# Attention with latent keys and a feed-forward layer: a whole head's values in one block over four column quarters

### What is the reference?

```python
c_q  = x @ W_DQ + b_DQ;  c_kv = x @ W_DKV + b_DKV          # 128 -> 32
q = concat(c_q @ W_UQ + b_UQ, c_q @ W_QR + b_QR)           # 8 heads, 128 + 32
k = concat(c_kv @ W_UK + b_UK, x @ W_KR + b_KR)            # W_KR shared by the heads
v = c_kv @ W_UV + b_UV
o = softmax(q @ k.T / sqrt(160)) @ v
x = layernorm(x + o @ W_O + b_O)
x = layernorm(x + (silu(x @ wg.T) * (x @ wu.T)) @ wd.T)    # weights int32 / 127, 384 hidden
```

### What was edited?

The values of a head are contracted in one block, at the first step of the next head: 16 key tiles over four column quarters, each with its own partial result on 32 partitions, and as a fifth round the sums of the head's four steps, each folded by GpSimd to 128x256 and multiplied by 32 columns of ones into the other half of `ctx_ps`. `wvo` is laid out four times along the partitions, so that the projection adds the quarters; the sums have a matmul of their own against a column of 1/32. The output bias, the values' bias included, is now made once by nine matmuls at steps 1 and 2 and added to the residual by GpSimd. There are more buffers for `p_f` and `p_fold`, GpSimd's copy of the later heads' queries goes to ScalarE, and in the second step of a head the pieces come ahead of the scores.

```diff
-    VG = 3
+    VG = P // R                                  # 4
-    NP = 6
+    NP, NF = 8, 8
# GpSimd
-            for g in range(NG - 2):
-                add_halves(g)
-                if g % 2:
-                    fold(g)
-                if queries_in(g) is not None:
-                    queries_hi(queries_in(g))
+            for g in range(NG - 2):
+                add_halves(g)
+                fold(g)
+                if g == STEPS:
+                    biased_rows()
# ScalarE
+                if hd >= Q_EARLY:
+                    nc.scalar.copy(q_hl[0:FEAT, head_cols(hd)], query_ps(hd)[0:FEAT, :]).then_inc(qhi_late, 1)
...
-                if s == 0 and hd:
+                if s == 1 and hd:
                     context(hd - 1)
-                if s == 2 and hd:
-                    sums(hd - 1)
# TensorE: output weights, of each head
-                    last = nc.tensor.matmul(ctx_ps[0:CR, h * D:(h + 1) * D], uv2_sb[:, hd, :], wo_sb[:, hd, :],
-                                            start=True, stop=True)
+                    for q in range(VG):
+                        last = nc.tensor.matmul(ctx_ps[q * R:(q + 1) * R, h * D:(h + 1) * D], uv_sb[:, hd, :], wo_sb[:, hd, :],
+                                                start=True, stop=True, skip_group_check=True)
+            def output_bias(parts):
+                for n in parts:
+                    weights = bv_sb[:, n:n + 1] if n < HEADS else ones[:, 0:1]
+                    row = wo_sb[:, n, :] if n < HEADS else bo_sb
+                    last = nc.tensor.matmul(bias_out, weights.to_broadcast([P, P]), row,
+                                            start=(n == 0), stop=(n == HEADS), skip_group_check=True)
# TensorE: the block
+            def sum_of(g):
+                s = STEP[g][1]
+                return nc.tensor.matmul(sums_ps(STEP[g][0])[s * R:(s + 1) * R, :], ones[:, :], p_fold[g % NF][:, :],
+                                        start=True, stop=True, skip_group_check=True)
+            def contract(hd):
+                if hd:
+                    pe.wait_ge(ctx_ok, hd)
+                pe.wait_ge(pf_ok, (hd + 1) * STEPS)
+                for s in range(STEPS):
+                    for a in range(A):
+                        last = keys_times_values(hd * STEPS + s, a)
+                last.then_inc(pv_ok, 1)
+                pe.wait_ge(fold_ok, (hd + 1) * STEPS)
+                for s in range(STEPS):
+                    last = sum_of(hd * STEPS + s)
+                last.then_inc(ones_ok, 1)
# TensorE: projection
                 for t in range(TT):
-                    nc.tensor.matmul(outp(hd, t), ctx_sb[:, hd, t * P:(t + 1) * P], wvo[:, hd, :],
+                    nc.tensor.matmul(outp(hd, t)[:, 0:D], ctx_sb[:, hd, t * P:(t + 1) * P], wvo[:, hd, :],
+                                     start=True, stop=True)
+                if hd == HEADS - 1:
+                    pe.wait_ge(sum_out, 1)
+                for t in range(TT):
+                    nc.tensor.matmul(outp(hd, t)[:, D:OC], ctx_sb[:, hd, T + t * P:T + (t + 1) * P], per_row[:, :],
                                      start=True, stop=True).then_inc(outp_ok, 1)
# TensorE: the loop over g
+                if g == 1:
+                    pe.wait_ge(wvo_ok, 2)
+                    output_bias(range(5))
+                if first:                         # s == 1
+                    for n in pieces_at[g]:
+                        piece(n)
                 if g and g + 1 < NG:
                     scores(g + 1)
...
-                if g % 2:
-                    contract(g)
+                if g == 2:
+                    output_bias(range(5, HEADS + 1))
+                if not first:
+                    for n in pieces_at[g][PRE[3] if g == 0 else 0:]:
+                        piece(n)
                 if s == PROJECT_STEP and hd > 1:
...
                     project_context(hd - 2)
+                if s == PROJECT_STEP and hd:
...
+                    contract(hd - 1)
-            last_sums()
+            pe.wait_ge(added, (HEADS - 2) * TT)
+            project_context(HEADS - 2)
+            last_contract()
             project_context(HEADS - 1)
```

More of the change, by code:

```diff
@@ L14, with attention_ffn @@
 CORES = 8
-def attention_ffn(nc, x, xT, latw, qw, wqr, vw, bo, ffw, out):
+def attention_ffn(nc, x, xT, latw, qw, wqr, vw, ffw, out):
     P = 128
@@ L45, in attention_ffn @@
     HT = H // P
-    VG = 3
-    SUM = VG * R
-    CR = SUM + 1
+    VG = P // R
     OC = D + 1
@@ L52, in attention_ffn @@
     EPS = 1e-5
-    NP = 6
-    ADDS, SLOTS = 6, 2
+    NP, NF = 8, 8
     WARM_START, WARM_ROW, WARM_NORM = 11, 1, 11
@@ L103, in attention_ffn @@
         resid = sb("resid", [P, TT, D])
-        bo_sb = sb("bo_sb", [P, D])
         latw_sb = sb("latw_sb", list(latw.shape))
@@ L109, in attention_ffn @@
         vw_sb = sb("vw_sb", list(vw.shape))
-        uv2_sb, wo_sb = views(vw_sb, (HEADS, CR), (HEADS, D))
+        uv_sb, bv_sb, wo_sb, bo_sb = views(vw_sb, (HEADS, R), (HEADS,), (HEADS, D), (D,))
         wint = sb("wint", [P, 2 * H + HT * D], I32)
@@ L127, in attention_ffn @@
         vals = sb("vals", [P, KT, R])
-        ones = sb("ones", [P, 1])
+        ones = sb("ones", [P, R])
+        per_row = sb("per_row", [P, 1])
         cq = sb("cq", [RB, T])
@@ L140, in attention_ffn @@
         q_hm = sb("q_hm", [FEAT + 1, HEADS * T], F32R)
-        wvo = sb("wvo", [CR, HEADS, OC])
+        wvo = sb("wvo", [P, HEADS, D])
+        bias_sb = sb("bias_sb", [P, D])
         mx_part = sb("mx_part", [P, TILES, NC])
@@ L148, in attention_ffn @@
         p_half = [sb(f"p_half{n}", [P, 2 * T]) for n in range(4)]
-        p_fold = [sb(f"p_fold{n}", [P, T]) for n in range(2)]
-        ctx_sb = sb("ctx_sb", [CR, HEADS, T])
+        p_fold = [sb(f"p_fold{n}", [P, T]) for n in range(NF)]
+        ctx_sb = sb("ctx_sb", [P, HEADS, 2 * T])
         rden = sb("rden", [P, TILES])
@@ L181, in attention_ffn @@
             sem(n) for n in ("q_ps", "qhh_ok", "qhi_ok", "qlo_ok", "qhm_ok", "qhm_pool"))
-        wqr_ok = sem("wqr_ok")
+        wqr_ok, qhi_late = sem("wqr_ok"), sem("qhi_late")
         wvo_ps, wvo_ok = sem("wvo_ps"), sem("wvo_ok")
@@ L190, in attention_ffn @@
             sem(n) for n in ("half_ok", "fold_ok", "last_half", "last_fold", "ones_ok", "sum_out"))
+        bias_ps, bias_ok, bias_sum = sem("bias_ps"), sem("bias_ok"), sem("bias_sum")
         ctx_ok, outp_ok, den_ok, added = sem("ctx_ok"), sem("outp_ok"), sem("den_ok"), sem("added")
@@ L229, in outp, with sums_ps @@
             return bank(t)[:, 0:OC] if hd == HEADS - 1 else misc[:, t * 2 * P:t * 2 * P + OC]
+        def sums_ps(hd):
+            return bank(5)[:, 0:T] if hd == HEADS - 1 else ctx_ps[:, T:2 * T]
+        bias_out = ctx_ps[:, 0:D]
         CONST_ALL = 4
@@ L241, in _ @@
             sp.dma_start(wint[:, :], ffw).then_inc(in_ffn, 16)
-            sp.dma_start(bo_sb[:, :], bo.partition_broadcast(P)).then_inc(in_res, 16)
             sp.wait_ge(cqhi_ok, 1)
@@ L272, in keys_lo, with biased_rows @@
                                         ALU.subtract).then_inc(klo_ok, 1)
+            def biased_rows():
+                pool.wait_ge(in_res, 16)
+                pool.wait_ge(bias_ok, 1)
+                nc.gpsimd.tensor_tensor(resid[:, :, :], resid[:, :, :],
+                                        bias_sb[:, :].unsqueeze(1).to_broadcast([P, TT, D]), ALU.add).then_inc(resid_ok, 1)
             def queries_hi(hd):
@@ L309, in _ @@
                 queries_main(hd)
-            pool.wait_ge(in_res, 32)
-            nc.gpsimd.tensor_tensor(resid[:, :, :], resid[:, :, :],
-                                    bo_sb[:, :].unsqueeze(1).to_broadcast([P, TT, D]), ALU.add).then_inc(resid_ok, 1)
             def add_halves(g):
-                if g >= 4:
-                    pool.wait_ge(ones_ok, (g - 4) // 2 + 1)
                 pool.wait_ge(pf_ok, g + 1)
@@ L327, in fold @@
                 pool.wait_ge(half_ok, g + 1)
-                nc.gpsimd.tensor_tensor(p_fold[(g // 2) % 2][:, :], p_half[g % 4][:, 0:T], p_half[g % 4][:, T:2 * T],
+                if g >= NF:
+                    pool.wait_ge(ones_ok, (g - NF) // STEPS + 1)
+                nc.gpsimd.tensor_tensor(p_fold[g % NF][:, :], p_half[g % 4][:, 0:T], p_half[g % 4][:, T:2 * T],
                                         ALU.add).then_inc(fold_ok, 1)
@@ L384, in output_weights @@
                 act.wait_ge(wvo_ps, n + 1)
-                nc.scalar.copy(wvo[:, n * HEADS // 2:(n + 1) * HEADS // 2, 0:D],
-                               ctx_ps[0:CR, :].rearrange("p (h d) -> p h d", h=HEADS // 2)).then_inc(wvo_ok, 1)
+                nc.scalar.copy(wvo[:, n * HEADS // 2:(n + 1) * HEADS // 2, :],
+                               ctx_ps[:, :].rearrange("p (h d) -> p h d", h=HEADS // 2)).then_inc(wvo_ok, 1)
             def shift_row(hd):
@@ L393, in context, with last_context @@
             def context(hd):
[L395 to L401, removed]
+                act.wait_ge(ones_ok, hd + 1)
```

(99 more changed lines are left out.)

1 line of the change is left out of this document (removed).

### Where does the old version spend its time?

The page is one execution under the profiler, slowest core; times in us unless marked ns, Lnnn a source line. Parts: engine busy times, 40 slices in busy tenths (PEclk is TensorE's granted clock), DMA queues, the critical chain, the costliest instruction groups (busy, mean ns, idle before and its releaser), DMA issues.

```text
span 111.6 us, 2289 instructions; the slowest of 8 cores (110.3 to 111.6 us)
## 1 busy us (share of the span) xinstructions
PE 103.4 (93%) x847; PEld 71.5 (64%) x847; DVE 68.1 (61%) x159; ACT 56.3 (50%) x88; POOL 66.6 (60%) x77
## 2 busy tenths in 40 slices
PE   6989999999999999999999999999999999986920
PEld 2344457875957768594967768596676886542920
DVE  5203789479498484897698496767827014755442
ACT  3245493763456474365457456545735855921400
POOL 2028359549897766767679875967667697002020
PEclk9999999999999999999999999999999999999995
DMA  2899810010000000000000000000000000000001
GB/s 61 157 343 297 286 36 0 5 32 0 0 0 6 0 0 0 9 0 3 3 0 0 6 0 0 0 6 0 0 6 0 0 0 0 6 0 0 0 3 47
DMA packets 2095, 3.66 MB, mean 33 GB/s; under 512 B 257, under 2 KB 1123, under 8 KB 2084
## 3 DMA queue, kind: packets, MB, share of 16 engines
q1 hardware_dynamic: 1896, 3.21, 9.4%
q10 hardware_dynamic: 188, 0.30, 1.3%
HBM read 3.14 MB, written 0.13 MB: 29 GB/s over the span
## 4 chain that ended last, share of the span: by engine, by line
PE 79%; issue 7%; DMA 5%; DVE 4%; POOLq 1%; POOL 1%; SPq 0%; ACT 0%; DVEq 0%
PE score L708 16%; PE mscore L676 15%; PE ctx_ps L722 14%; PE score L709 14%; PE ctx_ps L717 7%; DMA xT_sb<-in_xT 5%; PE score L629 3%; PE misc L768 3%; DVE mx_part L446 2%; PE ctx_ps L650 2%; PE misc L636 2%; PE misc L683 1%; PE score L643 1%; POOLq L82 1%; POOL rstd L341 1%
## 5 line engine op out<-in xcount | busy, mean ns | idle before, releaser
L446 DVE TENSOR_REDUCE mx_part<-mscore 128x1 f32<-128x512 f32 x64 | 41.1, 684 | 18.5 <-PE mscore L676 18.1
L322 POOL TENSOR_TENSOR p_half<-p_f 128x512 f32<-128x512 f32 x30 | 39.7, 1324 | 15.0 <-ACT p_f L414 10.8
L414 ACT ACTIVATE p_f<-score 128x1024 f32<-128x1024 f32 x32 | 32.8, 1026 | 16.6 <-PE score L709 16.6
L708 PE MATMUL score<-q_hl,k_hi 128*128 128x256 f32 x128 | 34.0, 297 | 0.0
L709 PE MATMUL score<-q_hm,k_lo 65*128 65x256 f32 x128 | 32.2, 283 | 0.0
L708 PEld LDWEIGHTS score<-q_hl,k_hi 128*128 128x128 f32 x128 | 24.3, 190 | 3.7 <-issue 2.5
L709 PEld LDWEIGHTS score<-q_hm,k_lo 65*128 65x128 f32 x128 | 24.3, 190 | 0.4
L676 PE MATMUL mscore<-k_hi,q_hh 128*128 128x512 f32 x64 | 23.6, 427 | 0.5
L717 PE MATMUL ctx_ps<-p_f,vals 128*32 128x256 f32 x256 | 24.1, 384 | 0.0
L722 PE MATMUL ctx_ps<-p_half,ones 128*1 128x256 f32 x64 | 16.4, 378 | 0.0
L676 PEld LDWEIGHTS mscore<-k_hi,q_hh 128*128 128x128 f32 x64 | 10.9, 190 | 5.5 <-issue 4.4
(11 more groups left out here) (109 smaller groups left out, 106.8 us busy)
## 6 DMA issues: line engine op xcount, KB each, us to landing
xT_sb<-in_xT SPq DMA_DIRECT2D x4, 256.0 KB, 6.5
vw_sb<-in_vw SPq DMA_DIRECT2D x1, 900.0 KB, 9.1
wint<-in_ffw SPq DMA_DIRECT2D x1, 576.0 KB, 11.2
qw_sb<-in_qw ACTq DMA_DIRECT2D x1, 264.0 KB, 3.2
resid<-in_x SPq DMA_DIRECT2D x1, 128.0 KB, 9.7
out<-resid SPq DMA_DIRECT2D x2, 64.0 KB, 1.6
wq_parts<-wq_lo SPq DMA_DIRECT2D x1, 82.5 KB
latw_sb<-in_latw SPq DMA_DIRECT2D x1, 81.5 KB, 3.0
```

What stands on the lines that cost most here:

```text
L322: nc.gpsimd.tensor_tensor(p_half[g % 4][:, :], p_f[g % NP][:, 0:2 * T], p_f[g % NP][:, 2 * T:4 * T], ALU.add).then_inc(half_ok, 1)
L414: nc.scalar.activation(p_f[g % NP][:, :], score[g % 2][:, :], ACT.Exp, scale=SCALE).then_inc(pf_ok, 1)
L446: nc.vector.reduce_max(mx_part[:, hd * TT + t, c:c + 1], bank(4 + n % 2), AX.X).then_inc(piece_max, 1)
L708: nc.tensor.matmul(o, k_hi2[:, kt], q_hl[:, head_cols(hd)], start=True, stop=False)
```

### How fast was the old version?

| | |
|---|---|
| time, median of 3 | 113.53 us (113.32 to 113.74) |
| profiled execution | 113.41 us; span of the slowest core 111.6 us |
| TensorE busy | 103.4 us (93% of the span) |
| VectorE, GpSimd, ScalarE busy | 68.1, 66.6, 56.3 us |
| chain that ended last | TensorE 79%, issue 7%, DMA 5%, VectorE 4% |
| `ctx_ps` in that chain | L722 (sums) 14%, L717 (values) 7% |
| maxima of pieces on VectorE, L446 | 64, of 684 ns |
| halves on GpSimd, L322 | 30, of 1,324 ns |

### Did it help?

The kernel now needs 1.6% more time.

The kernel after the change takes 115.33 us (median; 115.18 to 115.50), beside 113.45 us for the kernel before on the same chip: a ratio of 1.0163, 95% interval 1.0136 to 1.0190. It is 1.9 us slower; 112.0 us was forecast.

The account below looks back on a forecast made before the run. TensorE was taken to bound the kernel from the second head to the last. Gain 7 us, less 2.4 for projections, 2.0 bias, 0.6 output weights, leaves about 2; less 0.5 for waits: 112.0 us, range 110.3 to 113.6.

Parts of the forecast that it names:

- the block saves 7 us of TensorE: Values and sums: one block a head, about 2.5 us, replaces two of about 3.4 us together; 0.9 us less a head.
- waits for VectorE cost 0.5: Steps without a block and stalls of pieces behind the weight conversions were to give back 0.5 us for all.
- 1.6 us of TensorE in a bare step against 1.4 us of VectorE for two maxima: Three steps a head without a block: TensorE needs about 1.6 us for each, VectorE 1.4 us for two maxima.
- VectorE waits for TensorE from the second head on: From the second head to the last, TensorE bounds the kernel; VectorE, ScalarE and GpSimd wait there.
- TensorE keeps about 2 us of the gain: Of the 7 us gained by the blocks, about 2 us were to remain after TensorE's added matmuls.
- The block: Values and sums of a head: five rounds, 2.1 us, and one entry and exit, about 2.5 us in all.
- The entry of a block: Entering a block and the slower first score behind it were to cost about 0.3 us more per block.
- The sums' projection: Two more one-column matmuls in each head's projection, with full weight loads: 0.3 us a head, 2.4 us in all.
- The bias matmuls: Nine matmuls of two passes at steps 1 and 2, about 0.11 us a pass: 2.0 us.
- The output weights: From 16 passes to 64 narrow ones, four side by side: about 0.6 us more.
- Its fifteen more folds: GpSimd's added folds of 757 ns: some 8.3 us of each head's 9.2, still ahead of the sums.
- The rival that the prediction gave for a slower end: GpSimd's folds or the bare last steps hold up the sums by 0.5 us a head, 4 us in all; chance 0.11.

### Why was the prediction wrong?

It forecast 112.0 us, 1.5 us less than before, by three steps: the block saves 7 us of TensorE, the added matmuls take 5, and waits for VectorE cost 0.5. It measured 115.33 against 113.45, 1.9 us more. Two steps failed: TensorE's own work was to keep 2 us of gain and keeps nothing, and the waits cost 1.5 us or more in place of 0.5.

- **Main cause of the loss: the waits for VectorE, which the prediction put at 0.5 us for all.** With each maximum taken over half of its columns, the changed kernel took 110.64 us and the kernel before 110.51: the loss of 1.9 us was gone. VectorE has no more to do than before (68.1 us busy in both). But before, a block of 1.42 us stood behind the pieces of every second step, and VectorE worked off its maxima meanwhile. Now three steps of a head have only scores and pieces. In the shortest TensorE goes from one pair of pieces to the next in 1.43 us (61.50 to 62.93), and VectorE needs 1.29 us for two maxima and then 0.43 us for the next queries, one behind the other. The projection starts at 63.78 where the work of the pair ahead of it would end at 63.40: 0.38 us late, in each of four heads, where the waits before came to 0.15 us in three such heads and 0.60 in one. At the first weight conversion TensorE stands for 0.68 us, and the pair behind that takes 1.00 us where it takes 0.56 with half maxima; by starts the block there begins 1.3 us late, the largest single wait. By the trace, halving the maxima takes 3.85 us off the stretch from the first score to the end of the attention in the changed kernel, and 2.32 in the kernel before: 1.5 us more were lost to VectorE. One us of that lies in the stretch with the weight conversion, which was itself 0.7 us shorter in those runs, so the part of the maxima alone is not shown there.
- **Where the prediction's sum of the waits went wrong.** It named the mechanism, and set 1.6 us of TensorE in a bare step against 1.4 us of VectorE for two maxima; by that VectorE keeps up. It left the query subtraction of 0.43 us out of that step, and took 0.5 us for everything. It also said that VectorE waits for TensorE from the second head on, as the chain of waits runs through matmuls alone there. But two pieces are one row of the profile, and a wait between them counts as the row's time: the pair ahead of a head's first block took 0.72 us (69.91 to 70.63), and 0.57 with half maxima. Halving the maxima took 2.9 us off the kernel before, too.
- **"TensorE keeps about 2 us of the gain": it keeps nothing.** With the maxima halved in both kernels, the stretches from the first score to the end of the attention are 80.52 and 80.49 us. The forecast of 0.6 us less a head comes out as 0.15 (9.60 and 9.45 us). Term by term:
  - The block is 2.30 us, forecast 2.1 and 0.4 for the change of weights; that was right. Two blocks were 2.84 us, right too. The entry of a block, with the slower first score behind it, was over-priced at 0.3 us. The pair of pieces ahead of a head's first block takes 0.72 us instead of 0.47, but with half maxima 0.57: only 0.10 us was the entry, and 0.15 was a wait for VectorE. Another 0.10 us is in the first score behind the block. The Trainium skill (TensorEngine Tiling (Array Packing), Key Properties) says that a change of the tiling mode drains TensorE; the 0.10 us on either side of a block agree with that. The gain of the blocks was put at 7 us; with 0.54 us a head and eight entries fewer at 0.2 it is about 6, an estimate.
  - The sums' projection was put at 0.3 us a head, 2.4 in all, and measures 0.43; with the slower projection ahead of it, 0.59 (0.95 against 0.36), over 4 us in all by eight heads, an estimate. The Trainium skill (TensorE: Matmul & The Clock Gate, LDWEIGHTS) has the time of a weight load go by its columns; for 128 columns its formula gives 107 ns, an estimate. The trace agrees: four passes of one column each, with 128 columns of weights, take 0.43 us, 0.11 a pass. With the sums' matmuls left out for seven heads the kernel took 113.64 us, 1.7 us less.
  - The bias matmuls were put at 2.0 us and take 1.95 (1.14 and 0.81). With eight of the nine left out the kernel took 114.18 us: 1.15 us less, as the pieces then wait 0.64 us for VectorE where the first five of them stood.
  - The output weights were put at 0.6 us more, with no row for it; half of them takes 1.01 us against 0.87, so it is about 0.3.
- **GpSimd was judged rightly.** Its fifteen more folds, 747 ns each, are off the path: in the repeated heads the sums start before the values have ended (66.48 against 66.66 us).
- **The rival that the prediction gave for a slower end**, folds or the bare last steps holding up the sums, at 116 us, has nearly the measured time and the wrong mechanism: the sums are not held up in the repeated heads, and the stretch from the fifth query matmul to the end of the attention, with the last head's whole block, lost 0.28 us in all.
- **Is it the order or the amount of VectorE's work?** In the repeated heads it is the order: with the projection ahead of the pieces, and the query subtraction ahead of the maxima, a head takes 9.57 us, with all of VectorE's work in it. After the change it takes 9.91. The projection moved alone made it worse, 117.29 us, as TensorE then stood idle for 0.70 us a head, until that subtraction had been made. The kernel with both moves still took 115.60 us, because the first weight conversion held up the first head and, on two cores, the clock fell. On the six cores whose clock held it gave back about 0.9 of the 1.5 us lost between the first score and the end of the attention; that the whole loss can be ordered away was not shown.

### What carries over to other kernels?

Work of the bounding engine that stands between two of its dependent steps is also time for the other engine: before gathering several blocks into one, add up for each bare step what the other engine must do in it, its whole queue in order and not only the operation that repeats most. A pass of a one-column matmul with 128 columns of weights cost 0.11 us here, about as much as a pass of the 128 columns wide bias matmuls, so a separate matmul for sums is priced by its weights. And where a cost per entry is read from a gap, look what the gap waited for: here 0.15 of 0.25 us belonged to another engine, though the chain of waits showed matmuls alone.

### What did the runs show of the hardware?

- A wait of 1.26 us of TensorE, in a stretch where it was busy for 0.61 of 2.00 us, was followed on two of eight cores by a granted clock of 0.57 over the next 4 us, that is mostly the lower of its two levels, 1.2 and 2.4 GHz; the values of a head took 3.27 us in place of 1.75. On the other six cores the clock stayed at 1.00 behind the same wait. The Trainium skill (TensorE: Matmul & The Clock Gate, What's actually happening) has the clock at half after idleness and at full in sustained work; the fall on the two cores agrees in its direction, and the six show that this wait need not cost the clock.
- VectorE's conversion of 128x1152 integers is the same instruction in all kernels. It took 1.56 to 1.59 us in five of the six with whole maxima, 1.17 in the one without the bias matmuls, and 0.87 to 0.88 in the two with half maxima. GpSimd was adding beside it each time, and one of its operations there was longer too: a fold 1.12 to 1.13 us instead of 0.73, or an addition 1.79 instead of 1.28 (in one run two of them 3.06). That the two engines hold each other up was not tested.
